# Another merge of the three step queues in a four-layer conditioned transformer kernel: modulation products later, weight groups beside the MLPs, attention of the two streams interleaved by units

## The chip, the cores and the metric

The kernel runs on the 8 cores of one Trainium2 chip. Each core takes 8 of the 64 sequences, and the cores exchange nothing. The metric is the device time of the slowest core in microseconds (us). Each core has TensorE for matrix products (PE, its weight loads PEld), VectorE (DVE), ScalarE (ACT), GpSimd (POOL) and SyncE (SP), which here only issues transfers. Each runs its own list of instructions strictly in the written order and waits at semaphores for the others.

## The reference

The input is x, 64 sequences of 64 tokens with 256 features, and a condition row of 256 features for each sequence. Four layers follow one another. In each, the condition goes through a product that gives scales, shifts and gates (the modulation), and these modify the normalised activations:

```
L0: q,k,v = LN(x) @ W + b; softmax(q) over features, softmax(k) over tokens
    y = q @ (k^T v);  h = LN(y)*(1+scale)+shift;  x += gate * (silu(h) @ out_W + out_b)
L1, L2: shift, scale, gate (x2) = silu(c) @ Wc + bc
    xm = LN(x)*(1+scale)+shift;  x += gate * attention(xm)           # 16 heads of 16, softmax
    xm = LN(x)*(1+scale)+shift;  x += gate * (gelu(xm @ W1 + b1) @ W2 + b2)   # 256 -> 1024 -> 256
L3: as a layer of attention and MLP with RMS norm, every product with
    activations rounded to 8 bits by row and weights rounded to -1, 0, 1:
    w_step = max(mean(|w|), eps);  wq = clip(round(w / w_step), -1, 1)
```

## The kernel before

A core splits its 8 sequences into two streams of four, stream 0 and stream 1, each of 256 tokens. The streams share weights and nothing else. A third list of work, called PREP, makes what both need: the modulation rows of each layer (steps `E`) and the ternary weights of layer 3 (steps `RAW`, `W`, `CLAMP`, `CAST`).

`stream_steps` and `prep_steps` write each list as a queue of named steps. `schedule` merges the three queues: the string `TURNS_TAKEN` has one digit for each of the 269 steps, and the digit says from which queue the next step is taken (0 and 1 the streams, 2 PREP). The order inside a queue is fixed. Each of the five engines then walks the same merged list, `STEPS`, and issues its own part of each step. So the string sets what stands in front of what on every engine, and which of two PSUM banks some products take (`bank_uses`).

The steps of a stream, named as in the code: `LN` gives row statistics (DVE) and 1/sqrt of the variance (POOL, L820); `LX` scales and shifts (DVE, L965 and L851) with the modulation rows in `mod`; `XT` and `XU` transpose (PE L469, then an ACT copy L662); `Q`, `K`, `V` are products (PE L421). In layer 0 `KN` and `QN` make softmax numerators and sums, and `CTX` and `Y0` the linear attention. From layer 1 on, attention goes in four units of 32 rows: `S` scores (PE L543, DVE L1062 and L1065, ACT exp L720), `T` transposes (PE L549, ACT L726), `PV` products with the values (PE L556, DVE L1073 and L1076). `YT` transposes, `O` projects and adds to x (DVE L1084, L1087). `M1` and `M2` are the MLP of layers 1 and 2 (PE L421, ACT gelu L735; PE L582). Layer 3 has `SC` and `SCV` (scales), `YQ`, `F1`, `HQ`, `HT` and `F2` (quantised MLP).

In PREP, `CQ` rounds the condition row (DVE L880 to L883, PE L430). `E` of layer l and part i is a product with the condition as 8 stationary columns (PE L421 with `silu_t`), then additions on DVE (L899 to L902) into `mod_rows`. After a layer's last `E`, POOL folds rows (`fold`, L775) and stores them to HBM (L799). SP waits for this store and then loads the rows broadcast to all partitions (`load_mod`, L344). DVE's first `E` of a layer waits until the store of the layer before has landed, since `mod_rows` is used again. The SP step `WLOAD` waits for the last `E` of layer 1, because the modulation weights of layers 1 and 2 share `region`; PE's first `E` of layer 2 waits for that load. The raw weights of layer 3 come into the same `region` and wait for the last `E` of layer 2.

Of the kernel before, what the change touches and what calls it, by code (L numbers as in the profile page):

```python
# [62 lines left out]
def stream_steps():  # L63

    steps = [(0, x, 0) for x in ("LN", "LX", "XT", "K", "Q", "KN", "V", "QN", "KT", "QT")]
    steps += [(0, "CTX", e) for e in range(2)] + [(0, x, 0) for x in ("Y0", "YB", "LN2", "LX2", "SILU", "XU", "O")]
    for l in range(1, LAYERS):
        steps += [(l, "LN", 0), (l, "LX", 0), (l, "XT", 0)]
        steps += [(l, "SC", 0), (l, "SCV", 0)] * (l == 3)
        steps += [(l, "Q", 0), (l, "K", 0), (l, "V", 0)]  # L70
        for u in range(UNITS + 2):
            steps += [(l, "S", u)] * (u < UNITS) + [(l, "T", u - 1)] * (1 <= u <= UNITS) + [(l, "PV", u - 2)] * (u >= 2)
        steps += [(l, "YQ", 0)] * (l == 3) + [(l, "YT", 0)] + [(l, "SCO", 0)] * (l == 3)
        steps += [(l, "O", 0), (l, "LN2", 0), (l, "LX2", 0), (l, "XU", 0)]
        if l < 3:
            for f in range(FT // 2 + 1):
                steps += [(l, "M1", f)] * (f < FT // 2) + [(l, "M2", f - 1)] * (f >= 1)
        else:
            for t in range(TT + 1):
                steps += [(l, "F1", 2 * t), (l, "F1", 2 * t + 1)] * (t < TT)  # L80
                steps += [(l, "HT", 2 * t - 2), (l, "HT", 2 * t - 1), (l, "F2", t - 1)] * (t >= 1)
                steps += [(l, "HQ", t)] * (t < TT)
    return steps


def prep_steps():
    steps = [(0, "CQ", 0), (0, "E", 0)] + [(1, "E", c) for c in range(4)] + [(2, "WLOAD", 0)] + [(2, "E", c) for c in range(4)]
    steps += [(3, "RAW", 0), (3, "RAW", 1)]
    for g in range(len(QUANT)):
        steps += [(3, "W", g), (3, "CLAMP", g), (3, "CAST", g)] + [(3, "RAW", g + 2)] * (g < 2)  # L90
        steps += [(3, "E", 0), (3, "E", 1)] * (g == 1)
    return steps

TURNS_TAKEN = ("0021010001020011012112002121011000122011010121002111020010001100211010100110100101101102110011000100122002000011111212"
               "1110100122001100100100011001110111010120101022100002001102210201111020001001001001000010020010101101101010100111110110"
               "110110111000101001111111101010111")


def schedule():
    queues = [iter([(s, *x) for x in (prep_steps() if s == PREP else stream_steps())]) for s in range(STREAMS + 1)]
    steps = [next(queues[int(s)]) for s in TURNS_TAKEN]
    assert all(next(q, None) is None for q in queues)
# [1081 lines left out]
```

## Time and profile before

| | |
|---|---|
| median of 3 runs | 311.98 us (311.57 to 312.34) |
| span of the profiled execution, slowest core (core 1) | 303.0 us |
| what lies around the span (median less span) | 9.0 us |
| spans of the 8 cores | 290.4 to 303.0 us |
| busy on core 1: PE, PEld | 253.7 us (84%), 199.3 us (66%) |
| busy on core 1: DVE, ACT, POOL | 192.1, 127.0, 56.4 us |
| mean granted TensorE clock, core 1 | 0.858 |

The span runs from the first to the last instruction of a core. The time of a run includes what lies around it; a separate time for the profiled execution is not given, so the difference to the median stands for it. Busy shares say how full an engine is, not what it waits for. The granted clock is that of TensorE alone: at 1.0 it runs at 2.4 GHz and at 0.5 at 1.2 GHz, and the same product then takes nearly twice as long.

### The profile page before, as it was taken

How to read it: one execution, taken by the hardware profiler on the slowest of the kernel's cores; microseconds unless marked ns; L12 is line 12 of the kernel's file. 1: busy time of each engine (PE TensorE's matmuls, PEld its weight loads, DVE VectorE, ACT ScalarE, POOL GpSimd, SP SyncE). 2: the span in 40 equal slices, each digit the busy share in tenths (PEclk: the TensorE clock that was granted, in tenths of full speed). 3: DMA queues.
4: the chain of work that ended last, by engine and by line, in shares of the span. 5: the costliest groups of instructions: out<-in, count | busy, mean ns of one | idle time of the engine just before them, and what ended most of it. 6: DMA issues, size and time to landing. Idle time of an engine off the chain costs nothing.

```text
span 303.0 us, 4132 instructions; the slowest of 8 cores (290.4 to 303.0 us)
## 1 busy us (share of the span) xinstructions
PE 253.7 (84%) x1490; PEld 199.3 (66%) x1490; DVE 192.1 (63%) x458; ACT 127.0 (42%) x205; POOL 56.4 (19%) x61
## 2 busy tenths in 40 slices
PE   0489894899999699989999998999797899956674
PEld 0365472448789488878788985788676787742153
DVE  1967673696686772827474428686368668687843
ACT  0531013126763148354952210466583762533241
POOL 6105022137200220202000002443102102102100
PEclk9999997799999999999975557999999565597559
DMA  5999594899500530412300000031002000000001
GB/s 135 184 296 314 182 222 138 175 357 215 209 0 4 155 124 0 158 50 69 141 2 0 0 0 1 12 138 71 0 0 71 1 2 1 0 0 2 17 0 52
DMA packets 6995, 26.51 MB, mean 87 GB/s; under 512 B 1144, under 2 KB 1792, under 8 KB 5640
## 3 DMA queue, kind: packets, MB, share of 16 engines
q1 hardware_dynamic: 6848, 26.00, 29.0%
q0 software_dynamic: 128, 0.26, 0.3%
q8 instruction: 12, 0.20, 0.3%
q14 instruction: 7, 0.06, 0.1%
HBM read 25.47 MB, written 0.79 MB: 87 GB/s over the span
## 4 chain that ended last, share of the span: by engine, by line
PE 54%; DVE 13%; issue 11%; DMA 6%; POOL 6%; ACT 5%; SPq 2%; ACTq 0%; DVEq 0%; POOLq 0%
PE bankY L421 11%; PE bankD L421 9%; PE bankY L556 8%; PE bankS L582 7%; PE bankT L549 5%; DMA w_att<-in_w_att 4%; PE bankS L543 3%; PE bankD L543 3%; PE bankT L421 3%; DMA mods<-mod_rows 2%; POOL rstd L820 2%; DVE xm L851 2%; DVE q_max L859 1%; DVE xm L1076 1%; POOL xm L818 1%
## 5 line engine op out<-in xcount | busy, mean ns | idle before, releaser
L820 POOL TENSOR_TENSOR rstd<-var_eps,minus_half 128x2 f32<-128x2 f32 x16 | 13.9, 870 | 129.7 <-DVE var_eps L949 123.5
L556 PEld LDWEIGHTS bankY<-v_heads,probs_t 128*128 128x128 f32 x192 | 31.8, 251 | 2.3 <-DVE xm L1076 1.6
L556 PE MATMUL bankY<-v_heads,probs_t 128*128 128x68 f32 x192 | 32.6, 331 | 0.6 <-DVE xm L1076 0.5
L582 PE MATMUL bankS<-w,k_heads 128*128 128x256 f32 x128 | 30.3, 382 | 0.0
L720 ACT ACTIVATE probs<-probs 128x512 f32<-128x512 f32 x24 | 15.0, 630 | 31.2 <-DVE probs L1065 30.9
L582 PEld LDWEIGHTS bankS<-w,k_heads 128*128 128x128 f32 x128 | 23.8, 190 | 3.1 <-issue 0.2
L549 PE MATMUL bankT<-squares,probs 128*128 128x128 f32 x96 | 20.1, 347 | 4.6 <-ACT probs_t L726 2.8
L828 POOL TENSOR_TENSOR xs<-xs,mod 128x512 f32<-128x512 f32 x14 | 18.7, 1334 | 23.4 <-DVE xm L863 12.8
L549 PEld LDWEIGHTS bankT<-squares,probs 128*128 128x128 f32 x96 | 14.1, 181 | 9.3 <-issue 5.3
L421 PE MATMUL bankT<-region,silu_t 128*8 128x512 f32 (+1 forms) x36 | 15.2, 549 | 5.3 <-DMA region<-in_w_mod 4.4
L421 PE MATMUL bankY<-w_att,x_t 128*128 128x256 f32 x64 | 15.7, 388 | 2.5 <-issue 1.4
L851 DVE SCALAR_TENSOR_TENSOR xm<-xm,rstd,mod 128x256 f32<-128x256 f32 x32 | 14.1, 481 | 5.3 <-POOL rstd L820 5.2
L662 ACT COPY x_t<-bankD 128x512 f32<-128x512 f32 x10 | 7.7, 770 | 21.5 <-PE bankD L469 16.1
L543 PE MATMUL bankD<-k_heads,q_t 32*64 32x128 f32 x192 | 16.3, 319 | 0.0
L421 PE MATMUL bankD<-x_t,w 128*128 128x256 f32 x64 | 15.3, 381 | 0.7 <-issue 0.7
L421 PE MATMUL bankY<-x_t,w 128*128 128x256 f32 x64 | 15.2, 380 | 0.7 <-issue 0.7
L421 PEld LDWEIGHTS bankY<-w_att,x_t 128*128 128x128 f32 x64 | 11.5, 190 | 6.3 <-issue 5.0
L726 ACT COPY probs_t<-bankT 128x512 f32<-128x512 f32 x24 | 13.8, 574 | 3.9 <-PE bankT L549 3.8
L543 PE MATMUL bankS<-k_heads,q_t 32*64 32x128 f32 x192 | 14.8, 298 | 0.1
L1073 DVE RECIPROCAL total<-bankY 128x8 f32<-128x8 f32 x24 | 4.9, 205 | 15.7 <-PE bankY L556 15.7
L1076 DVE TENSOR_TENSOR xm<-bankY,total 64x128 f32<-64x128 f32 x48 | 13.9, 289 | 1.2
L421 PE MATMUL bankY<-x_t,w_att 128*128 128x256 f32 x48 | 13.4, 429 | 1.4 <-ACT x_t L662 1.1
(193 smaller groups left out, 496.3 us busy)
## 6 DMA issues: line engine op xcount, KB each, us to landing
mod<-mods SPq DMA_DIRECT2D x14, 512.0 KB, 5.1
w<-in_w SPq DMA_DIRECT2D x4, 1024.0 KB, 17.5
region<-in_raw SPq DMA_DIRECT2D x4, 1024.0 KB, 7.2
region<-in_w_mod SPq DMA_DIRECT2D x2, 1536.0 KB, 12.9
w_att<-in_w_att SPq DMA_DIRECT2D x6, 256.0 KB, 11.7
w_att<-in_w_att SPq DMA_DIRECT2D x2, 768.0 KB, 13.8
rows<-in_rows_att SPq DMA_DIRECT2D x1, 640.0 KB, 11.2
xs<-in_x SPq DMA_DIRECT2D x2, 256.0 KB, 5.3
```

The costliest lines, as they stand in the source:

```text
L421: ins = nc.tensor.matmul(o, a, b, start=(k == 0), stop=(k == len(moving) - 1))
L543: ins = nc.tensor.matmul(o[64 * e:64 * e + 64, n * P:(n + 1) * P], q_t[s][r, m, c:c + T], k_heads[s][r, m, :, c:c + T], start=True, stop=True)
L549: ins = nc.tensor.transpose(o[:, c * P:(c + 1) * P], probs[s][:, i % 2, c * P:(c + 1) * P], ident)
L556: ins = nc.tensor.matmul(o[:, c * 4 * VW:(c + 1) * 4 * VW], probs_t[s][:, i % 2, c * P:(c + 1) * P], v_heads[s][:, 2 * pair:2 * pair + 2, ...
L582: ins = nc.tensor.matmul(banks[s, "S"][:, t * D:(t + 1) * D], hid[s][:, i % 2, j * GT + t * P:j * GT + (t + 1) * P], w2[l][:, f, :], start ...
L662: ins = nc.scalar.copy(dst, o)
L720: nc.scalar.activation(probs[s][:, i % 2, :], probs[s][:, i % 2, :], ACT.Exp).then_inc(probs_ready[s], 1)
L726: drain(nc.scalar.copy(probs_t[s][:, i % 2, :], o), s, l, stage, i)
L820: nc.gpsimd.tensor_tensor(rstd[s][:, :], var_eps[s][:, :], minus_half[:, :], ALU.pow).then_inc(rstd_ready[s], 1)
L828: nc.gpsimd.tensor_tensor(xs[s][:, :, :], xs[s][:, :, :], mod[s][h][:, 3:4, :].to_broadcast([P, TT, D]), ALU.add).then_inc(bias_added[s], 1)
L851: ins = nc.vector.scalar_tensor_tensor(out=xm[s][:, t, :], in0=xm[s][:, t, :], scalar=rstd[s][:, t:t + 1], in1=mod[s][h][:, 1, :], op0=ALU ...
L1076: ins = nc.vector.tensor_tensor(yv[r, :, :, :], o[r, :, :, e, 0:HD], sums[r, :, :].unsqueeze(3).to_broadcast([64, 4, 2, HD]), ALU.mult)
```

## The change

Only the string changes. The steps, their instructions and their data are the same; the digits put them in another order:

```diff
-TURNS_TAKEN = ("0021010001020011012112002121011000122011010121002111020010001100211010100110100101101102110011000100122002000011111212"
...
+TURNS_TAKEN = ("0002110100102011000111012202110210200011110102010011010020100010011001110011111012022102101010000201010102102210011112"
...
```

At the start PE's order was, with the stream as the number at the bank's name:

```order
L430 MATMUL bankT0<-squares,cond_q 128x8 x2
L469 MATMUL bankD0<-squares,xm0 128x128 x4
L421 MATMUL bankY0<-x_t0,w_att0 128x256 x4
L421 MATMUL bankD0<-w_att0,probs_t0 128x256 x4
L469 MATMUL bankD1<-squares,xm1 128x128 x4
L421 MATMUL bankY0<-w_att0,x_t0 128x256 x4
```

and is now:

```order
L469 MATMUL bankD0<-squares,xm0 128x128 x4
L430 MATMUL bankT0<-squares,cond_q 128x8 x2
L421 MATMUL bankY0<-x_t0,w_att0 128x256 x4
L469 MATMUL bankD1<-squares,xm1 128x128 x4
L421 MATMUL bankD0<-w_att0,probs_t0 128x256 x4
L421 MATMUL bankY1<-x_t1,w_att0 128x256 x4
```

The transposes of stream 0 have moved ahead of the condition's (L430), and stream 1's transposes ahead of stream 0's query product. On DVE the copy that waits for stream 0's transposes (L971) has moved ahead of the condition's rounding, and on ACT a table load (one more in all, 146 rows for 145) stands ahead of the first copy.

In layer 1's attention the end of PE's order was (bankT with `silu_t` would be a modulation product):

```order
L556 MATMUL bankY1<-v_heads1,probs_t1 128x68 x4
L479 MATMUL bankD0<-squares,xm0 128x128 x4
L549 MATMUL bankT1<-squares,probs1 128x128 x4
L556 MATMUL bankY1<-v_heads1,probs_t1 128x68 x4
L421 MATMUL bankY0<-w_att1,x_t0 128x256 x4
```

and is now:

```order
L549 MATMUL bankT1<-squares,probs1 128x128 x4
L421 MATMUL bankT0<-region,silu_t 8x512 x2
L479 MATMUL bankD0<-squares,xm0 128x128 x4
L421 MATMUL bankT1<-region,silu_t 8x256 x2
L556 MATMUL bankY1<-v_heads1,probs_t1 128x68 x4
L421 MATMUL bankY0<-w_att1,x_t0 128x256 x4
```

Two modulation products of layer 2 now stand around stream 0's last transposes. A third (8x256) stands after the first score unit, and the fourth, the first of layer 2, behind stream 1's transposes of layer 0 where it stood in front of them. The modulation products of layer 1 stand behind stream 1's keys and queries of layer 0.

At the start of layer 3's attention DVE's order is now (before, both subtractions L1065 of stream 0 stood directly behind its values, L1055):

```order
L1055 SCALAR_TENSOR_TENSOR probs_t0<-bankY0,v_step0,rows 128x256 x2
L842 BN_STATS stat1<-xs1 128x6 x2
L845 BN_AGGR mean_var1<-stat1 128x2 x2
L945 TENSOR_TENSOR mean_sq1<-mean_var1 128x2
L946 SCALAR_TENSOR_TENSOR var_eps1<-mean_var1,mean_sq1 128x2
L1062 TENSOR_REDUCE peak0<-bankS0 128x8
L1065 TENSOR_TENSOR probs0<-bankS0,peak0 128x512
L851 SCALAR_TENSOR_TENSOR xm1<-xm1,rstd1,mod10 128x256 x2
L859 TENSOR_REDUCE q_max1<-xm1 128x2
```

Stream 1's MLP of layer 2 is now whole in front of stream 0's layer 3 products, and the layer 3 attentions of both streams follow each other unit by unit. Other moves: `RAW` 3 and `CAST` 1 earlier, `CAST` 3 later, `E` 0 of layer 3 in front of the attention of layer 2. The order on POOL and SP is the same as before.

## Rows read from the trace of the kernel before

**Rows 1.** Cores: span and mean granted TensorE clock of two of eight.
```profile
core 1: 303.0 us, clock 0.858
...
core 3: 290.4 us, clock 0.900
```
**Rows 2.** The chain that ended last, shares of the span by engine.
```profile
PE 54%; DVE 13%; issue 11%; DMA 6%; POOL 6%; ACT 5%; SPq 2%; ACTq 0%; DVEq 0%; POOLq 0%
```
**Rows 3.** Timeline, first 20 us: start us, us, engine, line, operation [idle before <-releaser].
```profile
7.99 1.28 ACT L634 ACT_TABLE_LOAD   x1 [7.99 <-DMA cond_rows<-in_cond]
...
8.49 0.88 DVE L851 SCALAR_TENSOR_TENSOR xm<-xm,rstd,mod 128x256 f32<-128x256 f32 x2
...
9.29 0.40 DVE L880 TENSOR_REDUCE cond_max<-cond_rows 8x1 f32<-8x256 f32 x1
...
10.57 0.35 PE L430 MATMUL bankT<-squares,cond_q 8*128 8x8 f32 x2 [10.57 <-DVE cond_q L883]
...
10.85 1.11 PE L469 MATMUL bankD<-squares,xm 128*128 128x128 f32 x4
...
12.00 1.03 ACT L662 COPY x_t<-bankD 128x512 f32<-128x512 f32 x1 [0.77 <-PE bankD L469]
...
13.06 0.70 DVE L971 COPY probs_t<-x_t 128x512 f32<-128x512 f32 x1 [0.18 <-ACT x_t L662]
...
13.08 3.78 PE L421 MATMUL bankY<-x_t,w_att 128*128 128x256 f32 x8 [1.12 <-ACT x_t L662]
```
**Rows 4.** Timeline, 35 to 64 us: the modulation chain and the waits around it.
```profile
35.78 0.41 DVE L899 SCALAR_TENSOR_TENSOR mod_rows<-bankT,params 8x256 f32<-8x256 f32 x1 [2.92 <-DMA mods<-mod_rows]
...
42.39 0.56 POOL L799 DMA_DIRECT2D mods<-mod_rows  x1 [0.30 <-POOL mod_rows L775]
...
51.26 1.16 SPq L344 DMA_DIRECT2D mod<-mods  x2
...
51.46 3.57 PE L421 MATMUL bankT<-region,silu_t 128*8 128x512 f32 x4 [4.39 <-DMA region<-in_w_mod]
...
63.30 0.87 DVE L965 SCALAR_TENSOR_TENSOR xm<-xs,mean_var,mod 128x256 f32<-128x256 f32 x2
```
**Rows 5.** Transfers issued from 51 to 53 us: KB each, us to landing.
```profile
mod<-mods SPq DMA_DIRECT2D x2, 512.0 KB, 7.1
```
**Rows 6.** Line L799, four stores of modulation rows: us to landing.
```profile
DMA to landing us min/median/max: 2.9/5.5/8.8
```
**Rows 7.** Timeline of PE, 61 to 67 us: two of layer 2's modulation products.
```profile
61.39 1.88 PE L421 MATMUL bankT<-region,silu_t 128*8 128x512 f32 x4
...
66.02 1.03 PE L421 MATMUL bankT<-region,silu_t 128*8 128x256 f32 x4
```
**Rows 8.** Windows, layer 1's attention: us, then busy us of each engine, clock, DMA.
```profile
65.50:99.50 34.00, 33.73 (x293) 28.61 (x294) 24.34 (x56) 19.64 (x36) 8.86 (x8) 1.00 0.43 123
```
**Rows 9.** Timeline, POOL's fold of layer 2 (first of four alike) and PE.
```profile
71.81 1.26 POOL L775 TENSOR_TENSOR mod_rows<-mod_rows,params 8x512 f32<-8x512 f32 x1
...
136.49 1.97 PE L421 MATMUL bankD<-x_t,w_att 128*128 128x256 f32 x8 [1.18 <-issue]
...
185.68 1.57 PE L421 MATMUL bankT<-w_ada,cond_q_t 128*8 128x512 bf16 x4
...
217.81 0.57 PE L596 MATMUL bankD<-ones,dq 1*128 1x1 f32 x4 [0.99 <-ACT dq L741]
```
**Rows 10.** Windows of core 1: layer 3's attentions, then the tail.
```profile
226.80:267.70 40.90, 35.41 (x241) 29.98 (x240) 29.86 (x77) 21.27 (x34) 6.46 (x6) 0.67 0.04 14
267.70:301.00 33.30, 20.63 (x96) 12.41 (x96) 22.83 (x54) 10.74 (x18) 3.25 (x3) 0.69 0.04 12
```
**Rows 11.** The same work on core 4, attentions alone.
```profile
222.50:266.50 44.00, 39.03 (x241) 33.01 (x240) 30.00 (x77) 21.27 (x34) 6.46 (x6) 0.61 0.04 13
```
**Rows 12.** Windows 150 to 185 us (layer 2's attention), cores 1 and 3.
```profile
150.00:185.00 35.00, 33.45 (x207) 29.10 (x205) 16.47 (x39) 10.77 (x21) 0.00 (x0) 0.61 0.00 1
150.00:185.00 35.00, 32.41 (x261) 27.69 (x257) 28.04 (x68) 16.41 (x28) 6.05 (x7) 1.00 0.05 16
```

More of the change, by code:

```diff
@@ L92, in prep_steps @@
     return steps
-TURNS_TAKEN = ("0021010001020011012112002121011000122011010121002111020010001100211010100110100101101102110011000100122002000011111212"
-               "1110100122001100100100011001110111010120101022100002001102210201111020001001001001000010020010101101101010100111110110"
-               "110110111000101001111111101010111")
+TURNS_TAKEN = ("0002110100102011000111012202110210200011110102010011010020100010011001110011111012022102101010000201010102102210011112"
+               "1201201201012001011001000110100111101011011001210010002020101002011110011021000101001010200110110101011010111010010101"
+               "100112110101110000110101111000111")
 def schedule():
```

## The prediction

> **What bounds the kernel now.** I read the cores first. The slowest is core 1 with 303.0 us, the fastest core 3 with 290.4, at mean clocks of 0.858 and 0.900 [rows 1]. The same program on the same chip differs by 12.6 us, and the windows show one place of it: in layer 2's attention core 1 ran at a mean clock of 0.61 for 35 us, core 3 at 1.00, and both had PE busy for 32 to 33 us of the 35 [rows 12]. So clock is time wherever PE is full. The chain of waits is next: 54% of it is PE, 13% DVE, 6% transfers, 6% POOL [rows 2]. PE is the bound in the middle and not at the two ends. From 65.5 to 99.5 us it was busy 33.73 of 34.0 us [rows 8]; in layer 3's attentions 35.4 of 40.9, and in the tail 20.6 of 33.3 [rows 10]. The timeline shows what it waited for in the first 65 us: first operands (the first product starts at 13.08), and at 51.46 the modulation weights, 4.39 us. DVE waited 2.92 us at 35.78 for the store of layer 0's modulation rows [rows 3, 4].
>
> The profiled span is 303.0 us and the median 311.98, so 9.0 us lie around it. I sum on the span and add these.
>
> The order adds and removes no work. It can gain only idle time or clock, and it loses where a piece that lay in idle time goes into a full stretch.
>
> **Start.** ACT's table load now stands in front of the first copy and waits, as the copy does, for stream 0's transposes. These can start when `xm` is done, 8.49 + 0.88 = 9.4 us. From their start to ACT's it took 12.00 - 10.85 = 1.15 us, so the load starts at 10.5, takes 1.28, and the copy takes 1.03: 12.9, as before. But DVE's rounding of the condition is now behind its own copy L971 (0.70): it starts at 13.6 instead of 9.29, reaches PE 10.57 - 9.29 = 1.28 later, and PE's first large product, now queued behind that, starts at about 15.1 after 0.35 of PE instead of 13.08 [rows 3]. That is +2.0. Queued behind it are both streams' chains of layer 0, as stream 1's statistics also stand behind the rounding on DVE. I carry +2.5 to layer 0's rows, so their store also comes 2.5 later. Bounds are 0 (the weights of the queries and values set the pace anyway) and +4.
>
> The row for the table load shows 1.28 us, and the operation behind it starts at once at 9.28 [rows 3]. The Trainium skill (ScalarE: Activation LUTs, What ACT_TABLE_LOAD costs) says that a switch also costs a drain of about 1.38 us beside a load of 1.28. By that rule the start would be 1.4 us later again, an estimate from its figure; the trace speaks against it here, since the engine had nothing to drain.
>
> **Layer 0 to layer 1.** Two waits go. DVE now has five more operations of stream size (0.70 like L971) in front of layer 1's first modulation rows, 3.5 us, and these come 2.5 later, so the wait of 2.92 shrinks to under 1. PE's wait of 4.39 at 51.46 goes as well, since the first product of layer 2 stands behind stream 1's transposes. Stream 0's later steps of layer 0 then come some 6 us sooner. What is late next is the modulation itself. DVE makes layer 1's last row 2.5 us later from the start and behind three more operations (two context units and stream 0's `YB`, 2.1), so the store is issued at about 47.0 instead of 42.39. SP issued the loads at 51.26, so that store took 8.8 us, the longest of the four, while the modulation weights of layer 2 were under way; they are now issued just ahead of it again. With 8.8 for the store and 7.1 for the broadcast load, layer 1's scale can begin at 47.0 + 8.8 + 7.1 = 62.9, where it began at 63.30 [rows 4 to 6]. So the gain of both waits is 0.4, not 6. The bounds: a store of 2.9 us gives 57.0, a gain of 6.3; the start's +4 instead of +2.5 gives +1.1.
>
> **Layer 1's attention.** Three modulation products (two of 1.03 us, one of 1.88) lay between 59 and 67 us, in time in which PE waited for DVE, but for the last, which took 0.96 of full time [rows 7]. They now lie in the stretch in which PE is busy 99% [rows 8]. That is 3.9 - 0.96 = +3.0. The two at its end could instead cover transposes; before, these had no gap in front of them, so nothing is given back. Bounds are +1.0 and +3.9. POOL's fold of layer 2, four operations of 1.26 us with 0.6 to issue the store [rows 4, 9], now stands right ahead of stream 0's second normalisation. The rows are ready some 6 us ahead of the statistics, so I take +0.3, with bounds 0 and +2.
>
> **Layer 2.** Stream 1's last `M2` product (1.7 us) now covers the 1.18 us gap ahead of stream 0's queries: -1.1. The two layer 3 modulation products stood together behind stream 1's last transposes, 1.57 us that hid the copy [rows 9]. They now stand apart in full stretches: +0.9 (0 to +1.6). The gap of 0.99 at 217.81 is covered by `M2` and a weight group [rows 9]: -1.0. `CAST` 3 and `RAW` 3 lie far from their users either way, at nothing; if ACT were the bound they would cost their 2 us.
>
> **Layer 3.** Three small products and two score units of stream 0 go behind stream 1's last MLP product, so that product ends 2.8 us sooner. From there to stream 1's last `PV` it took 40.9 us on core 1, 35.4 of them PE [rows 10]. In the new order DVE must do stream 1's statistics and rounding between stream 0's first two score units, and nothing of the MLP is left to cover it: I count gaps of about 6 us (before 5.5). Stream 0's first two `F1` products leave this part (1.4). At the same clock that is 40.9 + 2.8 + 0.5 - 1.4 - 2.8 = 40.0, so -0.9. But PE now does scores, transposes and `PV` of both streams without the dense `M2` products between, and it was in such a stretch that core 1's clock fell in layer 2 [rows 12]. Core 4 needed 44.0 us for the same work at 0.61 instead of 0.67 [rows 11]. I take 1.5 times this difference of 3.1, since the stretch is longer: +4.6. The tail loses DVE's wait for the other stream's `F2` in part, and does more of stream 0: -2. Together +1.7; bounds -4 (same clock, tail better filled) and +8 (all at the half level).
>
> **Sum.** -0.4 + 3.0 + 0.3 - 1.1 + 0.9 - 1.0 + 1.7 = +3.4, so 306.4 us of span and 315.4 us of run time. The start's loss is in the 62.9 and not counted again.
>
> **Rivals.**
> 1. *The store lands sooner, and both removed waits are kept.* For it: the four stores took from 2.9 to 8.8 us [rows 6]. Against it: this store meets the same weight transfer. With 2.9 us the time is 5.9 less: 309.5. Against 311.98 it is faster once the store takes under 5.4 us (8.8 less the 3.4 of the sum).
> The Trainium skill (DMA: Bandwidth & Descriptors, Anatomy of one DMA) puts the fixed cost of a transfer at about 2.0 us, mostly completion. By this rule the store would be over at 49 and the estimate would be near 309; rows 4 and 6 show four times that for the same store.
> 2. *The clock holds.* The fall in layer 2's attention is missing on core 3 [rows 12], so it hangs on little; if the new phase spares all eight cores, most of the 12.6 us between cores 1 and 3 goes, say 9: 306.5. Against it: layer 2's units keep nearly their order, and the slowest of eight counts.
> 3. *The clock falls more.* Layer 1's attention kept 1.00 [rows 8]. With its dense products farther ahead and 8-column products in it, a fall as in layer 2 would cost another 5 us, and layer 3 wholly at the half level 6: 321.
> 4. *The gaps are worth more than the lost cover.* If layer 3's interleaving fills its gaps (5.5 of 40.9 and 12.7 of 33.3, rows 10) by 4 us more than I count, the time is 311.5, no change.
>
> **How the numbers follow.** Forecast 0.42, rivals 1 to 4: 0.15, 0.13, 0.16, 0.14. A measurement of this kernel can tell 0.3% (0.9 us) from no change. Faster: all of rivals 1 and 2 but 0.04, and 0.04 of rival 4, 0.28. Same: 0.13, from rival 4 and the forecast's lower side. Slower: 0.59. The range takes the forecast's own 311 to 320 and reaches to 307 for rivals 1 and 2 and to 321 for rival 3.
>
> **What would show it.** Right: first large product near 15 us; no wait of PE for `region`; stream 0's scale of layer 1 (L965) at 62 to 64, its idle time ended by a transfer; PE full through layer 1's attention, its end 3 us later than before (99.5); gaps of 2 to 3 us around the first scores of layer 3; clock near 0.6 there. Wrong: L965 at 57 to 60, or a mean clock above 0.9 on the slowest core.

## The result and the profile after

| | before | after |
|---|---|---|
| median of the runs, same chip | 311.92 us (311.57 to 312.34) | 318.41 us (315.67 to 321.01) |
| profiled execution: span, slowest core | 303.0 us, core 1 | 316.3 us, core 5 |
| spans of the 8 cores | 290.4 to 303.0 | 301.7 to 316.3 |

The change makes the kernel slower: after to before 1.0232, with a 95% interval of 1.0118 to 1.0346, some 7 us. The ratios, and the medians beside them in the experiments, leave out executions in which one die ran at a lower clock than the other (the others are called kept), and the profiled executions of e4, e7, e8 and e9 are among those left out, so I read from them only what cores of both dies share. The forecast was 315.4 us, slower by 3.4.

The order of the views is that of the prediction. First the cores of after, which answer to [rows 1]:

```profile
core 3: 301.7 us, clock 0.868
core 4: 316.2 us, clock 0.809
core 5: 316.3 us, clock 0.825
```

Even the fastest core is 11.3 us behind the fastest of before, and the mean clocks are lower. The chain of waits of after (core 5) answers to [rows 2]:

```profile
PE 72%; DVE 10%; DMA 6%; issue 5%; ACT 3%; POOL 3%; SPq 1%; ACTq 0%; DVEq 0%; POOLq 0%
```

PE's share rose from 54% to 72%, and those of DVE (13% to 10%), POOL (6% to 3%) and "issue" (11% to 5%) fell; transfers kept 6%. DVE's wait for the store and PE's wait for `region` are gone from this core's timeline, and the kernel became slower all the same. The start, from the timeline of core 5 (start us, us, engine, line, operation, idle time before it and its releaser), against [rows 3]:

```profile
7.92 1.11 PE L469 MATMUL bankD<-squares,xm 128*128 128x128 f32 x4 [7.92 <-DMA cols<-in_cols]
...
9.12 1.28 ACT L662 ACT_TABLE_LOAD   x1 [9.12 <-PE bankD L469]
...
10.42 1.02 ACT L662 COPY x_t<-bankD 128x512 f32<-128x512 f32 x1
...
11.48 0.69 DVE L971 COPY probs_t<-x_t 128x512 f32<-128x512 f32 x1 [4.18 <-ACT x_t L662]
12.06 0.38 DVE L880 TENSOR_REDUCE cond_max<-cond_rows 8x1 f32<-8x256 f32 x1
...
13.31 0.35 PE L430 MATMUL bankT<-squares,cond_q 8*128 8x8 f32 x2 [4.28 <-DVE cond_q L883]
...
13.60 3.78 PE L421 MATMUL bankY<-x_t,w_att 128*128 128x256 f32 x8
```

The chain is the one that was forecast: the copy, then the condition's rounding, then the small product, then the first large one. It begins earlier than the forecast said (transposes at 7.92, not 9.4), so it ends at 13.60 and not near 15. Its end is 0.5 us later than in before's slowest core, and 1.8 over all eight (medians 11.8 and 13.6).

The end of layer 0, against [rows 4]:

```profile
47.63 0.57 POOL L799 DMA_DIRECT2D mods<-mod_rows  x1 [0.30 <-POOL mod_rows L775]
...
55.24 1.15 SPq L344 DMA_DIRECT2D mod<-mods  x2
...
60.83 0.88 DVE L965 SCALAR_TENSOR_TENSOR xm<-xs,mean_var,mod 128x256 f32<-128x256 f32 x2 [0.96 <-DMA mod<-mods]
```

The store is issued at 47.63 (forecast 47.0), the scale L965 waits 0.96 us for the rows and begins at 60.83 (forecast 62.9, before 63.30).

For the rest I cut each core's span at five places that any order has: the first query product of layer 1, and the last additions to x (L1087) of layer 1's attention, layer 1's MLP, layer 2's attention; then the last addition of the kernel (L1110), some 2 us ahead of the end of the span. The windows of these four stretches, first of before's core 1, then of after's core 5, then of after's core 3 (us; busy us of PE, PEld, DVE, ACT, POOL, with instructions; granted clock; DMA share; GB/s):

```profile
67.29:106.50 39.21, 36.23 (x306) 31.02 (x307) 28.80 (x68) 20.21 (x38) 9.82 (x9) 1.00 0.43 123
106.50:136.30 29.80, 28.81 (x140) 25.19 (x138) 14.94 (x34) 15.60 (x25) 4.27 (x4) 1.00 0.22 77
136.30:192.00 55.70, 52.45 (x311) 43.64 (x312) 31.94 (x74) 22.32 (x41) 5.56 (x6) 0.72 0.08 29
192.00:300.82 108.82, 89.04 (x527) 70.42 (x525) 73.21 (x171) 54.10 (x84) 18.61 (x16) 0.78 0.07 24
```
```profile
64.59:112.70 48.11, 44.28 (x316) 34.63 (x316) 30.67 (x71) 19.85 (x37) 10.28 (x9) 0.90 0.45 130
112.70:148.10 35.40, 35.23 (x147) 30.07 (x148) 15.82 (x34) 17.29 (x27) 5.18 (x4) 0.87 0.30 97
148.10:197.60 49.50, 45.13 (x303) 38.46 (x301) 29.62 (x71) 20.72 (x38) 4.11 (x4) 0.79 0.10 33
197.60:314.10 116.50, 94.40 (x528) 76.36 (x528) 75.29 (x174) 54.29 (x85) 17.40 (x17) 0.74 0.10 23
```
```profile
62.92:107.60 44.68, 40.77 (x318) 32.32 (x319) 30.84 (x71) 20.35 (x38) 10.29 (x9) 1.00 0.38 99
107.60:140.70 33.10, 33.10 (x147) 28.68 (x146) 15.97 (x34) 17.59 (x27) 5.19 (x4) 0.90 0.43 111
```

Two kinds of loss stand in these rows. One belongs to the order: at the same clock of 1.00, layer 1's attention took 39.21 us in before and 44.68 in after. The other is clock: layer 1's MLP has 33.1 us of PE work at 0.90, where before had 28.8 at 1.00 (1.4 of the difference is work that now lies in this stretch, as the same 147 instructions took 30.2 at 1.00 when the kernel ran again, below). Read as a rule: length less PE busy is what gaps cost, and if it hardly changes while the length does, look at the clock.

### The profile page after: what moved, and what is told of

It is laid out like the page before. It is cut to its first block, busy times and chain, and to the rows that moved or that the text cites. A ratio compares the mean times of both kernels' runs of the same rounds, so it can differ in the third digit from the quotient of the medians.

```text
span 316.3 us, 4132 instructions; the slowest of 8 cores (301.7 to 316.3 us)
## 1 busy us (share of the span) xinstructions
PE 263.6 (83%) x1490; PEld 209.0 (66%) x1490; DVE 194.7 (62%) x458; ACT 128.2 (41%) x206; POOL 54.9 (17%) x61
## 4 chain that ended last, share of the span: by engine, by line
PE 72%; DVE 10%; DMA 6%; issue 5%; ACT 3%; POOL 3%; SPq 1%; ACTq 0%; DVEq 0%; POOLq 0%
PE bankY L421 15%; PE bankD L421 11%; PE bankS L582 9%; PE bankY L556 7%; PE bankT L421 5%; PE bankT L549 5%; PE bankD L543 5%; PE bankS L543 5%; DMA mods<-mod_rows 2%; PE bankD L469 2%; DMA mod<-mods 2%; DVE xm L851 2%; DMA cols<-in_cols 2%; ACT probs_t L758 1%; PE bankY L469 1%
## 5 line engine op out<-in xcount | busy, mean ns | idle before, releaser
L582 PE MATMUL bankS<-w,k_heads 128*128 128x256 f32 x128 | 33.1, 405 | 0.0
L582 PEld LDWEIGHTS bankS<-w,k_heads 128*128 128x128 f32 x128 | 25.6, 204 | 3.7
L421 PE MATMUL bankY<-w_att,x_t 128*128 128x256 f32 x64 | 19.3, 455 | 1.0 <-issue 1.0
L469 PE MATMUL bankD<-squares,xm 128*128 128x128 f32 x40 | 7.8, 329 | 14.8 <-DMA cols<-in_cols 7.9
L421 PE MATMUL bankY<-x_t,w 128*128 128x256 f32 x64 | 18.2, 436 | 0.7 <-issue 0.7
L421 PEld LDWEIGHTS bankY<-w_att,x_t 128*128 128x128 f32 x64 | 14.0, 229 | 4.9 <-issue 2.6
L469 PEld LDWEIGHTS bankD<-squares,xm 128*128 128x128 f32 x40 | 5.7, 170 | 17.4 <-issue 9.0
L543 PEld LDWEIGHTS bankS<-k_heads,q_t 32*64 32x64 f32 x192 | 12.6, 154 | 5.5 <-issue 5.3
L421 PEld LDWEIGHTS bankY<-x_t,w 128*128 128x128 f32 x64 | 13.8, 220 | 3.3 <-issue 1.1
L818 POOL TENSOR_TENSOR xm<-xs,mod 128x512 f32<-128x512 f32 x4 | 5.1, 1266 | 61.6 <-DVE xs L1093 39.8
```

Of the source, the lines that this page charges most:

```text
L421: ins = nc.tensor.matmul(o, a, b, start=(k == 0), stop=(k == len(moving) - 1))
L469: ins = nc.tensor.transpose(o[:, c:c + P], xm[s][:, t, k * P:(k + 1) * P], ident)
L543: ins = nc.tensor.matmul(o[64 * e:64 * e + 64, n * P:(n + 1) * P], q_t[s][r, m, c:c + T], k_heads[s][r, m, :, c:c + T], start=True, stop=True)
L582: ins = nc.tensor.matmul(banks[s, "S"][:, t * D:(t + 1) * D], hid[s][:, i % 2, j * GT + t * P:j * GT + (t + 1) * P], w2[l][:, f, :], start ...
L818: nc.gpsimd.tensor_tensor(xm[s][:, :, :], xs[s][:, :, :], mod[s][h][:, 0:1, :].to_broadcast([P, TT, D]), ALU.mult).then_inc(x_scaled[s], 1)
```

## The experiments

In the diffs BEFORE and AFTER are the two strings, cut by position. At positions 36, 93 and 176 both have taken the same number of steps from each queue, so one can be spliced to the other. Times of before come from the same chip as those of the kernel beside it; three chips were used (e1 to e4, e5 to e8, e9 to e12), and before took 305.5, 304.5 and 305.5 us on them (medians of 14, 9 and 12 kept executions). The row of before in the table is from its first trace. The table has what the profiled executions show: medians over eight cores, in us. "First" is the first large product; att and MLP are the stretches as above; "rest" runs from layer 2's attention to the last addition.

| kernel | first | L965 at | layer 1 att | layer 1 MLP | layer 2 att | rest |
|---|---|---|---|---|---|---|
| before | 11.8 | 60.7 | 39.2 | 29.8 | 54.0 | 110.1 |
| after | 13.6 | 60.3 | 45.5 | 33.2 | 49.3 | 115.9 |
| after again | 13.7 | 58.7 | 46.4 | 31.8 | 50.6 | 115.5 |
| e2, end alone | 11.8 | 61.0 | 39.7 | 29.9 | 54.1 | 111.8 |
| e3, layer 1 attention alone | 11.7 | 57.7 | 45.6 | 30.0 | 54.8 | 108.8 |
| e4, start alone | 13.7 | 64.1 | 40.4 | 30.0 | 54.0 | 107.6 |
| e5, layer 1 MLP and layer 2 attention | 12.0 | 60.6 | 40.0 | 30.7 | 49.5 | 111.8 |
| e6, one product moved | 11.6 | 58.4 | 40.5 | 30.0 | 46.5 | 110.2 |
| e7, three products moved | 11.7 | 61.0 | 47.0 | 30.2 | 54.1 | 108.8 |
| e8, units only | 11.5 | 59.1 | 43.7 | 30.0 | 54.0 | 108.3 |
| e9, MLP first | 11.6 | 60.8 | 39.3 | 29.8 | 54.0 | 115.0 |
| e10, units interleaved | 11.7 | 61.2 | 39.8 | 29.9 | 54.0 | 115.1 |
| e11, five steps of the start | 13.6 | 61.4 | 40.1 | 30.1 | 54.0 | 110.1 |
| e12, two gains | 11.8 | 58.4 | 40.6 | 30.5 | 50.7 | 110.4 |

**After once more.**

> The changed kernel once more, as it is. Theory O (the order sets the clock): the half-level pieces in layer 3 and the level 0.81 in the dense stretches (119 to 141 us and 205 to 233 us) come again on most cores, and the ratio to the kernel before is again 1.02 to 1.03. Rival C (the 0.81 belonged to that execution or chip, not to the order): no 0.81 level in this trace, or the kernel before shows it as well, and the ratio is nearer 1.01, which is what the forecast of 3.4 us would give.

The two kept executions took 313.48 and 313.71 us (the two left out 336.1 and 339.2), before 305.5: about 1.027. The 0.81 did not come: in the same dense MLP stretch core 5 now had a clock of 1.00. Four other cores had 0.94 there, from a piece at the half level that began at the end of the attention, and with them the median is 31.8 us. Rival C was right on the level and wrong on its price, since the ratio did not shrink. The half level in layer 3 came again. The window of core 5's MLP, then its last stretch:

```profile
107.60:137.90 30.30, 30.20 (x147) 26.35 (x146) 15.80 (x34) 16.76 (x27) 5.18 (x4) 1.00 0.45 122
...
178.10:292.88 114.78, 94.62 (x528) 77.12 (x528) 75.24 (x174) 54.24 (x85) 17.41 (x17) 0.73 0.07 23
```

**The end alone (layer 2's last MLPs and layer 3).**

> The order of before, with that of after only from position 176 of 269 on: the end of layer 2's MLPs and the whole of layer 3, where the two streams' attentions follow each other unit by unit. Theory L (layer 3 costs by its own order): its segment was 6.8 us longer and the end of layer 2's MLP 1.6 us shorter in the median core, so this kernel is about 5 us slower than before (1.015 to 1.02). Rival H (the loss of layer 3 came from what was ahead of it, the clock having been spent in the dense stretches): within 1 us of before (0.997 to 1.004).

```diff
-turns = BEFORE
+turns = BEFORE[:176] + AFTER[176:]
```

308.3 us to 305.5, ratio 1.0091 (1.0049 to 1.0134). Slower, by half of what theory L said. The window of its core 0:

```profile
189.90:304.99 115.09, 94.87 (x525) 77.80 (x525) 73.45 (x171) 53.44 (x84) 17.71 (x16) 0.72 0.07 23
```

PE was idle for 20.2 of these 115.1 us; in before for 19.8 of 108.8. So the interleaving neither filled gaps nor made any. What changed between these two cores is the clock, from 0.78 to 0.72, and with it the same work took 5.8 us more of PE. This is the widest pair: three other cores of the same execution took 109.0 to 109.1, and the medians are 111.8 and 110.1.

**Layer 1's attention alone.**

> The order of before, with that of after only from position 36 to 93: the end of layer 0 and layer 1's attention, with the layer 2 modulation products in it. Theory M (the moved products and the units' order cost their time there): layer 1's attention ends 5 to 6 us later than in before, and layer 1's clock is about 0.74 on some cores behind it; the run is 4 to 6 us slower (1.013 to 1.019). Forecast's own term: +3.3 (1.010). Rival S (a late start is absorbed by the wait for the modulation rows or given back by the throttle later): under 1 us (0.997 to 1.003).

```diff
-turns = BEFORE
+turns = BEFORE[:36] + AFTER[36:93] + BEFORE[93:]
```

309.2 to 305.5, ratio 1.0112 (1.0058 to 1.0166): theory M on the attention (45.6 us for 39.2) and the forecast's number on the whole. What lies between is the other effect of this piece: L965 began at 57.7 instead of 61, because PE's wait for the weights was gone. Four of the eight cores ran the stretch itself at 0.90 to 0.94 (46.3 to 48.3 us); behind it only one core was slower (layer 1's MLP at 0.93), and none at the 0.74 that was expected. Window of core 0, at full clock:

```profile
64.11:108.80 44.69, 40.78 (x318) 32.32 (x319) 30.83 (x70) 20.36 (x38) 10.29 (x9) 1.00 0.37 102
```

**The start alone.**

> The order of before, with that of after only in positions 0 to 35: the start and layer 0. Theory W (the modulation chain sets the end of layer 0, whatever is ahead of it): layer 1's scale of stream 0 within 1.5 us of 63.3, the end within 1 us of before (0.997 to 1.003), though the first large product comes at 13.6 instead of 13.1. Rival F (the forecast's first term: the rounding behind the copy delays all of layer 0): first product at 15, end 2 us later (1.006). Rival G (the two removed waits are kept): layer 1 begins 2 us earlier and the run is 2 us faster (0.993).

```diff
-turns = BEFORE
+turns = AFTER[:36] + BEFORE[36:]
```

Inconclusive in time: the one kept execution took 304.31 (before 305.5), the four that are left out 308.4 to 309.4. The marks speak for a loss: first product 13.7 for 11.8, L965 at 64.1 for the 61.0 of e2, whose start is that of before. Theory W falls, since L965 moved by 3. The trace shows the way. In this order layer 1's modulation products stand later, so its rows are stored at 46.3 instead of 40.2 (medians), and the load into `region`, which waits for the last of them, is issued at 44.2 instead of 37.9. PE's wait for it grows from 3.4 to 6.2 us. Core 0 of e4:

```profile
53.66 3.46 PE L421 MATMUL bankT<-region,silu_t 128*8 128x512 f32 x4 [6.89 <-DMA region<-in_w_mod]
```

In the company of the next piece, as in after, the start costs less: L965 at 58.7 in after again and 57.7 in e3, as PE does not wait there.

**Layer 1's MLPs and layer 2's attention alone.**

> The order of before, with that of after only from position 93 to 175: layer 1's MLPs and layer 2's attention. In the changed kernel's two executions the stretch from layer 1's end to layer 2's attention's end was 3.4 to 4.7 us shorter for the attention and 2 to 3.4 us longer for the MLP (median core). Theory P (both belong to the order): the two differences come back here, the sum leaves the run 1 to 3 us faster than before (0.990 to 0.997). Rival Q (the shorter attention was a matter of the clock, since what came before it had run slower): 51 us to 54 us between the marks as in before, and the run is 0 to 2 us slower.

```diff
-turns = BEFORE
+turns = BEFORE[:93] + AFTER[93:176] + BEFORE[176:]
```

303.5 to 304.5, ratio 0.9979 (0.9935 to 1.0022): no difference that can be told. Of the 4.5 us gained in layer 2's attention more than half is a shift of the marks: 0.9 come back in layer 1's MLP and 1.7 in the rest. This piece costs nothing that can be told.

**One product moved.**

> The order of before with one step moved: the first modulation product of layer 2 stands behind stream 1's transposes of layer 0 (directly ahead of the second one), so that PE no longer waits 4 to 5 us for its weights ahead of stream 0's layer 0 output. Theory R (that wait was on the path, since the modulation rows of layer 1 come only just after it): layer 1's scale L965 comes 2.5 to 3 us earlier counted from the first product, the run is 2 to 3 us faster (0.990 to 0.994). Rival K, the forecast's step (the store and the load of the modulation rows set the time of L965): L965 moves by under 0.5 us and the run is within 0.3% (0.997 to 1.003).

```diff
 PREP 2.WLOAD
-PREP 2.E0
 s0.SILU, s1.YB, s1.LN2, s0.XU, s1.LX2, s0.O, s1.SILU
+PREP 2.E0
 PREP 2.E1, s1.XU
```

Theory R holds on the path: L965 came 2.3 us sooner (58.4; 60.7 in before's first trace, 60.6 and 61.0 in e5 and e7 on the same chip). The forecast's step falls. In the time of the run nothing can be told by this run alone: the two kept executions took 302.25 and 306.16, before 304.5. Timeline of core 0, from the step that had waited 4 to 5 us for `region` to L965:

```profile
54.47 3.37 PE L421 MATMUL bankT<-region,silu_t 128*8 128x512 f32 x8
...
58.22 0.73 DVE L842 BATCH_NORM_STATS2 stat<-xs 128x6 f32<-128x256 f32 x2
...
59.34 0.88 DVE L965 SCALAR_TENSOR_TENSOR xm<-xs,mean_var,mod 128x256 f32<-128x256 f32 x2
```

No wait stands at either end.

**The products of layer 1's attention, and the units without them.**

> The order of before with only three modulation products of layer 2 moved to where after has them in layer 1's attention (and the raw weights' transfer behind them). Theory N (the products account for nearly all of the +6.1 us from layer 1's first query product to its end): that stretch is 45 us instead of 39.5, the run 4 us slower than before (1.013). Rival U (the rest is the units' order): 43 us, +3.3 as in the forecast, the run 2.5 to 3 us slower (1.009).

```diff
+PREP 2.E1   (ahead of s0.1.S1)
+PREP 2.E2   (ahead of s0.1.YT)
+PREP 2.E3, 3.RAW0   (behind it; all four removed where before has them)
```

> The order of before, with that of after from position 36 to 92 for the streams, while the modulation products of layer 2 stand early again, at the border of layers 0 and 1. Theory N: layer 1's attention takes 40 us as in before, and as the wait for the weights is gone, the run is 1 to 3 us faster than before (0.990 to 0.997). Rival U: attention 42 us or more, the run no faster than before.

```diff
-turns = BEFORE
+turns = BEFORE[:36] + AFTER[36:93], with 2.E1, 2.E2, 2.E3 back at layer 1's LX, Q, K + BEFORE[93:]
```

With the products alone: 312.55 us in the one kept execution of four, to 304.5. With the units alone: 311.4, ratio 1.0246 (1.0174 to 1.0317), from three kept of six executions. Windows of layer 1's attention: e7 on core 4, e8 on core 5:

```profile
57.79:102.70 44.91, 40.57 (x318) 32.15 (x319) 30.80 (x70) 20.41 (x38) 9.86 (x9) 1.00 0.28 72
```
```profile
66.16:109.90 43.74, 39.37 (x311) 32.90 (x311) 29.62 (x69) 20.28 (x38) 9.82 (x9) 0.96 0.41 121
```

Theory N is right on e7's stretch (44.9 at full clock), and both theories are far off on its run. The units alone also cost, as rival U said: of the 4.5 us more on core 5 (43.74 for 39.21) one product (1.03) belongs to the window, and 1.4 us are new gaps (43.74 - 39.37 = 4.4, before 3.0). Most of the other 2.1 goes with the clock, which is 0.96 there (at 0.96 before's own cores took 40.6, 1.4 more than at 1.00). The two losses overlap when both are there, with 3.9 of gaps. What neither foresaw is the clock on most cores: in e7 the stretch took 47.0 in the median core, 2.1 more than at full clock. In the kept execution the cores' spans are 303.2 to 310.5, and the slowest of eight is the time.

**Two halves of layer 3.**

> The order of before; from position 176 on, stream 1's last MLP of layer 2 stands whole ahead of stream 0's layer 3 products as in after, but stream 1's attention of layer 3 follows stream 0's as far behind as in before. With the whole end of after's order the stretch from layer 2's attention to the end took 111.8 us instead of 107 to 110 (median core), with the same 20 us of PE idle and a clock of 0.73 instead of 0.77. Theory I (the interleaved units keep PE for longer in the work that runs at the half level): here the clock is 0.76 to 0.78, the stretch 107 to 110 us, the run within 1 us of before (0.997 to 1.003). Rival J (the dense MLP products ahead are what costs the clock): 111 to 112 us, clock 0.73, the run 3 us slower (1.009).

```diff
-turns = BEFORE
+turns = BEFORE[:176] + AFTER[176:197] + the steps left, in before's order
```

> The other half: stream 1's last MLP products of layer 2 stay spread between stream 0's layer 3 products as in before, and from stream 0's second score unit on the attentions of the two streams follow each other as in after. Theory I: the stretch from layer 2's attention to the end takes 111 us or more at a clock of 0.73 to 0.74, the run 3 us slower (1.009). Rival J: 107 to 110 us at 0.77, within 1 us of before.

```diff
-turns = BEFORE
+turns = BEFORE[:200] + the steps left, in after's order
```

e9: ratio 1.0232 (1.0205 to 1.0260) by the record. But only one of its six executions (307.5 to 313.4 us) is a kept one, 311.32, which is 1.019 of before's 305.5; its size is known no finer than 1.02. e10: 311.0 to 305.5, ratio 1.0161 (1.0135 to 1.0188). Theories I and J both fall: each half alone costs more than the two together (1.0091). The last stretch, e9 on core 1, then e10 on core 4:

```profile
185.50:300.50 115.00, 95.58 (x520) 76.22 (x518) 73.35 (x172) 53.30 (x83) 17.77 (x16) 0.70 0.07 23
```
```profile
190.20:305.86 115.66, 93.38 (x517) 76.42 (x518) 74.00 (x171) 53.19 (x83) 18.66 (x16) 0.72 0.09 23
```

In e9 PE was idle 19.4 us, less than in before (19.8), and the stretch took 115.0 us on seven of the eight cores, all at 0.70, the lowest clock of all orders; e11 on the same chip took 110.1 at 0.77. In e10 the clock is 0.72 and the gaps grew too, from 20.2 to 22.0 between the medians, so some 2 of its 5 us are idle time. The work is the same in all of them. That the loss of e9 is clock is shown; what in an order makes the clock stay low is not settled by these runs.

**The first five steps.**

> The order of before with only its first five steps as in after: stream 0's transposes ahead of the condition's rounding. With the whole of after's start the first large product came at 13.7 us instead of 11.7 (medians over the cores of the same chip) and layer 1's scale another 1.2 us later than that. Theory V, the forecast's first term: these five steps are the +2.0; first product at 13.5 to 14, layer 1's scale 2 us later, the run 1 to 2 us slower (1.003 to 1.007). Rival X (the start of a core depends on when its inputs land, and the order of five small steps is hidden behind that): first product at 11.5 to 12.3, the run within 0.5 us of before.

```diff
-turns = BEFORE
+turns = AFTER[:5] + BEFORE[5:]
```

304.8 to 305.5, ratio 0.9988 (0.9948 to 1.0028). The first product is 1.9 us later, as theory V says, and it costs nothing in the run, as X says: L965 came 0.2 to 0.6 us later than in e9 and e10 on the same chip. The wait for `region` did not take the delay up, as it is no shorter (3.5 us in the median core, 2.8 and 3.5 in e9 and e10). Most of the delay is gone before: layer 0's rows are stored 0.8 to 0.9 us later, layer 1's 0.0 to 0.9. What took it up in layer 0 is open.

**The two pieces that did not cost, together.**

> The two edits that did not cost, together: the first modulation product of layer 2 moved away from its wait (alone 2 us faster, 302.4 to 304.5), and after's order of layer 1's MLPs and layer 2's attention (alone 0.9979, interval 0.9935 to 1.0022). If both add up: 0.990 to 0.993 of before, some 2.5 us. If the second gives back in layer 2's MLP what it gains in the attention, as its marks say (attention 4.5 us shorter, MLP 3.7 us longer): 0.992 to 0.994, as with the first alone. If the earlier work meets the throttle and the slowest core loses it again: 0.997 to 1.000.

```diff
-turns = BEFORE
+turns = BEFORE[:93], with 2.E0 moved as in e6 + AFTER[93:176] + BEFORE[176:]
```

301.1 to 305.5, ratio 0.9845 (0.9805 to 0.9885): faster than both kernels, and by more than expected. L965 is 2.4 us earlier (58.4, in e9 on the same chip 60.8), and from the end of layer 1's attention to the end of the kernel it takes 30.5 + 50.7 + 110.4 = 191.6 us, where before's trace has 29.8 + 54.0 + 110.1 = 193.9. Layer 1's attention gave 1.4 of it back (40.6 for 39.2). Its slowest core in the profiled execution:

```profile
core 1: 297.8 us, clock 0.861
```

## Why the prediction was right or wrong

The direction was right and the time lay in the range, but the change was some twice what was forecast: the sum was +3.4 and the measured change is +6.5 between the medians of the first runs and +8.2 in the experiments (313.6 to 305.4). That 315.4 lies near the first runs' 318.4 is in part luck, as the next paragraph shows.

**From span to time: wrong.** I put 9.0 us around the span (303.0 against 311.98). In every execution that has both numbers the time is 2.0 to 2.1 us above the span of its slowest core (after: 318.39 and 316.3). If that holds for before's first trace too, its execution was one of about 305, as before's later runs were, and the timed ones had spans some 7 us longer. The forecast of 315.4 is 306.4 of span plus 9.0; that it lies near 318.4 is partly this error's doing, since the span was off by 9.9.

**Start: the size was right, the carry had the wrong source.** The first product came 1.8 us later for a forecast of 2.0. Of the 2.5 carried on, the first five steps alone delivered 0.2 to 0.6 at L965 and at most 0.9 at the store (e11). The store of layer 1's rows did come late, by 6.3 us between the medians (40.9 to 47.2; forecast 4.6), but e4 against e11 shows that most of it comes from the steps behind the first five, where layer 1's modulation products now stand behind more of both streams' work. The trace agrees with the forecast on the table load: 1.28 us, and the copy began 0.02 us behind its end, with no further drain.

**Layer 0 to layer 1: the step that failed in its mechanism.** I took the store and the load of the modulation rows (8.8 and 7.1 us) for what set L965 in before, and counted 0.4 for the two removed waits. The row in [rows 4] says otherwise: L965 at 63.30 has no wait behind its name, it follows its own statistics. What set it was PE's wait of 4.39 us for `region` and the product behind it, which took 3.57 us in place of the 1.88 of [rows 7], as the granted clock was 0.50 from 49.5 to 56.3 us. e6 takes this wait alone away and L965 comes 2.3 us sooner. In after the rows do come last, by 0.96 us, but from the store's issue to the rows it took 13.2 us (47.63 to 60.83) and not 15.9. In the first pair of executions the medians moved by 0.4 only, in the experiments by 2.3 (61.0 in e2 to 58.7), in after's favour. The second is inside the 57 to 60 that the forecast named as its sign of being wrong; on core 5 of the first trace L965 came at 60.83, between that and the 62 to 64 of its sign of being right. Rival 1 said that the gain of the waits would be kept, and it came in part; it did not save the change.

**Layer 1's attention: right in kind, mis-sized.** Forecast +3.3 with the fold (+3.0, bounds 1.0 and 3.9, and +0.3, bounds 0 and 2); measured +5.5 at full clock (39.2 to 44.7), above the products' bound and inside that of both terms only if the fold cost 1.6 or more, which no run tests. The three products are 3.9 us. Subtracting 0.96 for the one that had stood in full time was wrong, as that place, ahead of the first query product, got no shorter (4.0 us from L965 to it before, 3.7 after). 0.9 us are new gaps, above all ahead of stream 1's last transposes. They stand in the timelines of before's core 3 and after's core 5:

```profile
98.34 0.63 PE L479 MATMUL bankD<-squares,xm 128*128 128x128 f32 x4 [1.50 <-DVE xm L1076]
```
```profile
105.98 0.76 PE L479 MATMUL bankD<-squares,xm 128*128 128x128 f32 x4 [2.13 <-DVE xm L1076]
```

The remaining 0.6 is PE busy that no single row explains. On top comes the clock, up to 3.4 us on core 5 (0.90).

**Layer 2's entry and middle: right, and small.** The gap was covered (PE idle 1.0 before, 0.1 after, in layer 1's MLP stretch), and the piece as a whole, with two terms of the forecast in it (-1.1 and +0.9), is worth nothing that can be told (e5: -0.6 us, from -2.0 to +0.7). The third term, -1.0 for the gap at 217.81, lies in the end piece and was not taken alone.

**Layer 3: the reason was right, the size too small.** Its signs came: the first scores of stream 0 have gaps of 1.51 and 1.44 us around them on core 5, and the granted clock from 232.6 to 273.6 us was 0.58, PE busy 35.86 of 41.00 us.

```profile
235.39 0.76 PE L543 MATMUL bankS<-k_heads,q_t 32*64 32x128 f32 x10 [1.51 <-DVE probs_t L1055]
...
239.19 1.09 PE L549 MATMUL bankT<-squares,probs 128*128 128x128 f32 x4 [1.44 <-ACT probs L720]
```

The forecast put 4.6 us on the clock and took 2 off for a fuller tail. The tail did not fill (idle 19.8 and 20.2 us in the whole stretch). The clock cost 1.7 between the medians in e2 and 5.8 on its core 0, and after's last stretch is 5.8 us longer (115.9 to 110.1), of which 1.7 is work shifted from layer 2 (e5). So +4.1 against +1.7. Of the rivals, 3 (the clock falls more) is the one that the experiments bear out, in layer 1 and in layer 3; 2 and 4 did not come.

**Not tested.** The fold on POOL (+0.3) and the two layer 3 products apart (+0.9) were not taken alone; e5, which holds the second, shows no loss.

**What is left over.** The pieces alone give +3.4 (e3), +2.8 (e2) and -0.6 (e5) in run time, together 5.6 of the 8.2. By the median core's span of the kept executions they give 3.5, 2.9 and 0.0, and the start 2.6, together 9.0 for a measured 8.9, so the pieces add up; how much of the start's share reaches the slowest core is open, as e4 has one kept execution only, and that one was no slower than before.

## What to carry to other kernels

Look at the end of the row of the instruction that you think is late: if it names no releaser, it waited for nothing but the instruction ahead of it on its engine, and the chain has to be followed back from there; here it led to a wait of PE of 4.39 us whose end the forecast counted as no gain. Work moved out of a wait is only free if it lands in another; here three products of 3.9 us in a stretch with PE at 99% cost 5.7 us at full clock (e7). Edits that seem worth nothing one by one can add up: e6 and e5 alone could not be told from before in time, and together (e12) they took 1.5% off. And when an order leaves PE's idle time as it is and the kernel still gets slower, read the clock of the stretch in each core: orders of the same steps ran the last stretch at 0.70 to 0.78 here.

## What the runs showed of the hardware

**A third level of the clock.** In after's first profiled execution parts of the dense MLP stretches of layers 1 and 2 ran at 0.81 on all eight cores, 8 to 15 us at a time, and six of the cores had a piece of it in layer 0 as well (5 to 15 us). Core 4, then two windows of core 5:

```profile
125.20:140.20 15.00, 15.00 (x61) 12.74 (x60) 6.86 (x16) 7.01 (x12) 2.14 (x2) 0.81 0.30 105
```
```profile
125.20:140.20 15.00, 15.00 (x61) 12.75 (x60) 6.47 (x13) 5.90 (x11) 2.92 (x3) 0.82 0.31 104
220.00:232.00 12.00, 12.00 (x57) 9.87 (x55) 4.78 (x10) 6.70 (x8) 1.27 (x1) 0.81 0.08 24
```

The Trainium skill (TensorE: Matmul & The Clock Gate, Part 1: The HAM clock gate) tells of a peak-current limiter that takes a die to 13/16 (0.81) once three of its cores run dense matmuls, and holds it while the load lasts. The value agrees. That it must come does not: the same kernel, with the same load on all eight cores, had 1.00 in layer 1's MLP when run again (30.20 us of PE busy in 30.30), and none of the twelve profiled executions of the experiments, on three chips, shows 0.81. In that stretch it costs about 3 us (33.1 for 30.3). Both kernels were 5 to 6.5 us slower in the first runs than in the experiments; that the level is the reason is only argued for before, whose trace does not show it.

**The clock differs between cores that do the same work.** In layer 2's attention the same instructions took 43.4 us on one core of before's trace (clock 1.00), 46.5 on two (0.93) and 54 to 56 on the other five (0.72 to 0.78). e2, e4, e6, e7, e9 and e11, with the same order there, also have cores at 43.4 us, while in e3, e8 and e10 all eight cores took 54 to 56. In e6 five of eight cores took 43 to 47 us and had spans of 287.8 to 292.9; the time was still 302.25, since two of the others took 54 and ended at 299.2 and 300.2.
